# Three uses of two PSUM banks in another order: a state-space stage on one Trainium2 core

## What was changed

The banks' order was: z2, z3; output product; main 0 and 1; main 2 and 3. It becomes: z2, z3; main 0 and 1; output product; main 2 and 3. So main 0 and 1 wait for z2 and z3 to be copied, the output product waits for the convolutions of main 0 and 1, and main 2 and 3 wait for the output to be taken. The slots of nearly all of this work are set anew on PE, ScalarE and VectorE.

```diff
-        PE_OUT, PE_Z, PE_MAIN, PE_DELTA, PE_BC, PE_NEXT, PE_TURN = (3, 6), (0, 1), (5, 8, 13, 16), 31, 32, (34, 40), (46, 47, 51, 54)
-        ACT_Y, ACT_OUT, ACT_Z, ACT_MAIN, ACT_SILU = 2, (13, 18), (8, 9), (18, 20, 24, 29), 33
-        ACT_RAW, ACT_SOFT, ACT_BC, ACT_NEXT, ACT_XN, ACT_TURN = (36, 38, 41, 44), 46, 42, (52, 53), (51, 53, 55, 59), (62, 63)
-        DVE_OUT, DVE_CONV, DVE_RSTD, ACT_KEEP = (33, 62), (17, 18, 27, 29), 40, 5
+        PE_OUT, PE_Z, PE_MAIN, PE_DELTA, PE_BC, PE_NEXT, PE_TURN = (4, 6), (0, 3), (2, 3, 14, 15), 31, 32, (37, 38), (44, 46, 47, 52)
+        ACT_Y, ACT_OUT, ACT_Z, ACT_MAIN, ACT_SILU = 2, (14, 19), (8, 10), (8, 12, 24, 26), 33
+        ACT_RAW, ACT_SOFT, ACT_BC, ACT_NEXT, ACT_XN, ACT_TURN = (36, 40, 43, 45), 46, 41, (47, 49), (48, 50, 53, 56), (60, 61)
+        DVE_OUT, DVE_CONV, DVE_RSTD, ACT_KEEP = (16, 18), (7, 10, 26, 29), 33, 5
...
                 elif use in ("main0", "main1"):
                     if c == 0:
                         pe.wait_ge(S["h_set"], int(use[4]) + 1)
-                    elif c == 1:
-                        pe.wait_ge(S["z_copied"], int(use[4]) + 3)
                     else:
-                        pe.wait_ge(S["out_added"], (c - 2) * 2 + int(use[4]) + 1)
-                elif use in ("main2", "main3", "bc", "delta"):
-                    pe.wait_ge(S["conv_done"], c * MD + ("main2", "main3", "bc", "delta").index(use) + 1)
+                        pe.wait_ge(S["z_copied"], (c - 1) * MD + int(use[4]) + 3)
+                elif use in ("main2", "main3"):
+                    if c < 2:
+                        pe.wait_ge(S["conv_done"], c * MD + int(use[4]) - 1)
+                    else:
+                        pe.wait_ge(S["out_added"], (c - 2) * 2 + int(use[4]) - 1)
+                elif use in ("bc", "delta"):
+                    pe.wait_ge(S["conv_done"], c * MD + ("bc", "delta").index(use) + 3)
...
                 elif use in ("out0", "out1"):
-                    if c + 1 < CHUNKS:
+                    if c + 2 < CHUNKS:
+                        pe.wait_ge(S["conv_done"], (c + 2) * MD + int(use[3]) + 1)
+                    elif c + 1 < CHUNKS:
                         pe.wait_ge(S["z_copied"], (c + 1) * MD + int(use[3]) + 3)
...
+                    if c + 1 < CHUNKS and k in PE_MAIN[0:2]:
+                        project(c + 1, PE_MAIN.index(k))
                     if c and k in PE_OUT:
                         out_product(c - 1, PE_OUT.index(k))
                     if c + 1 < CHUNKS:
-                        if k in PE_MAIN:
+                        if k in PE_MAIN[2:4]:
                             project(c + 1, PE_MAIN.index(k))
```

## What the kernel has to compute

```python
# x: (4, 1024, 256); inner width 512, 16 states per channel
h  = layernorm(x) * (1 + ca) + sa
x_main, z = split(h @ W_in)                      # 512 + 512 columns
x_conv = silu(causal_depthwise_conv(x_main, conv_w, conv_b))   # 4 taps
delta_raw, B_in, C_in = split(x_conv @ W_x)      # 1 + 16 + 16 columns
delta = softplus(delta_raw * dt_w + dt_b)
h_t = exp(delta * A) * h_{t-1} + (delta * x_conv) * B_in       # a scan over time
y = sum_n(h_t * C_in) + D * x_conv
x = x + ga * ((y * silu(z)) @ W_out)
```

## Where the time went without the edit

| | before |
|---|---|
| median of 3 runs | 3205.35 us (3204.8 to 3205.85) |
| profiled execution: time / span | 3207.55 us / 3205.8 us |
| granted TensorE clock, mean | 0.917 of full speed |
| PE busy | 2630.8 us (82%) |
| VectorE (DVE) busy | 2032.4 us (63%) |
| ScalarE (ACT) busy | 1157.7 us (36%) |
| GpSimd (POOL) busy | 1084.1 us (34%) |

### Profiler output for the unedited kernel

How to read it: one execution, slowest core, us unless ns; L and a number is a source line. 1 busy time by engine, 2 the same in 40 slices (tenths; PEclk the granted TensorE clock), 3 DMA queues, 4 the chain that set the end, 5 groups by cost and what they waited for, 6 DMA issues and landing times. The chain is left out here.

```text
span 3205.8 us, 37476 instructions
## 1 busy us (share of the span) xinstructions
PE 2630.8 (82%) x11376; PEld 1721.3 (54%) x11377; DVE 2032.4 (63%) x4180; ACT 1157.7 (36%) x2271; POOL 1084.1 (34%) x475
## 2 busy tenths in 40 slices
PE   6788888888886329998599999989999999299970
PEld 3233333343333317775377767776767777277760
DVE  4999999999997302221676677757785676311126
ACT  4556656656652102222133323323432333011110
POOL 1698899899893340000210010021020001100016
PEclk8899999999997559999799999999999999599995
DMA  4454554555552521112200000000000000234424
GB/s 153 153 169 154 184 181 159 177 168 169 176 185 94 196 107 59 60 59 85 65 17 1 1 19 3 9 28 19 1 27 1 1 1 27 78 103 134 128 88 145
DMA packets 150091, 287.15 MB, mean 90 GB/s; under 512 B 16124, under 2 KB 101420, under 8 KB 149164
## 3 DMA queue, kind: packets, MB, share of 16 engines
q1 hardware_dynamic: 137100, 249.54, 24.3%
q0 software_dynamic: 12288, 33.57, 3.3%
q10 hardware_dynamic: 544, 2.10, 0.2%
HBM read 219.30 MB, written 61.65 MB: 88 GB/s over the span
## 5 line engine op out<-in xcount | busy, mean ns | idle before, releaser
L675 POOL TENSOR_TENSOR dbx<-u,b_all 128x2048 f32<-128x2048 f32 x128 | 577.6, 4527 | 109.5 <-DVE u L749 52.1
L415 PE MATMUL y_ps<-hc,ident 128*128 128x512 f32 x768 | 406.4, 647 | 121.7 <-DVE hc L829 120.5
L568 ACT ACTIVATE da_ps<-delta,a_neg 128x512 f32<-128x512 f32 x512 | 346.5, 689 | 329.4 <-DVE hc L829 322.8
L1802 ACT COPY at_pt<-at_pt_ps 128x512 f32<-128x512 f32 (+3 forms) x384 | 171.3, 481 | 502.2 <-PE at_pt_ps L1692 500.9
L1558 POOL DMA_INDIRECT at_y<-outs,slot_of x64 | 62.6, 979 | 820.3 <-DVE x L1842 457.9
L415 PEld LDWEIGHTS y_ps<-hc,ident 128*128 128x128 f32 x768 | 139.8, 199 | 348.1 <-DVE hc L829 252.4
L1704 PE MATMUL at_o_ps<-at_pt,at_v 128*128 128x128 f32 x2304 | 299.9, 275 | 2.9 <-DVE at_attn L2011 2.9
L1681 PE MATMUL at_s_ps<-at_qk 128*128 128x512 f32 (+3 forms) x768 | 291.5, 489 | 5.0 <-DVE at_v L1987 3.1
L1588 POOL DMA_INDIRECT slots<-at_r_rows,slot_of x64 | 63.6, 994 | 670.8 <-DVE slot_of L1940 652.5
L1704 PEld LDWEIGHTS at_o_ps<-at_pt,at_v 128*128 128x128 f32 x2304 | 277.4, 192 | 11.7 <-issue 11.3
L1792 ACT ACTIVATE at_probs<-at_s_ps,at_small 128x128 f32<-128x128 f32 (+7 forms) x256 | 191.5, 748 | 232.9 <-DVE at_small L1998 232.7
(11 more groups left out here) (280 smaller groups left out, 4582.1 us busy)
## 6 DMA issues: line engine op xcount, KB each, us to landing
b_all<-bc_rows SPq DMA_DIRECT2D x128, 512.0 KB, 4.6
c_all<-bc_rows SPq DMA_DIRECT2D x128, 512.0 KB, 4.9
e_w<-L_ffn_w SPq DMA_DIRECT2D x32, 512.0 KB, 6.7
slots<-zeros SPq DMA_DIRECT2D x40, 256.0 KB, 5.4
e_xs<-slots SPq DMA_DIRECT2D x16, 640.0 KB, 5.7
outs<-e_ys SPq DMA_DIRECT2D x16, 640.0 KB, 4.0
slots<-zeros SPq DMA_DIRECT2D x24, 384.0 KB, 6.3
w<-L_ffn_W SPq DMA_DIRECT2D x24, 384.0 KB, 9.0
```

The lines of the kernel that those rows point to most:

```text
L415: mm = nc.tensor.matmul(y_ps[par][:], sh.ident[:], hc[:, at % RING_H, :], start=False, stop=last)
L568: nc.scalar.activation(da_ps[s % RING_DA][:], delta[:, c % 2, m, :], ACT.Exp, scale=sh.a_neg[:, m, n:n + 1]).then_inc(S["da_ready"], 1)
L675: nc.gpsimd.tensor_tensor(dbx[:, at % RING_DBX], pair, rows, ALU.mult).then_inc(S["dbx_ready"], 1)
L1802: nc.scalar.copy(pt[:, n % 2, half * CT:half * CT + m, :], pt_ps[half][:, 0:m, :]).then_inc(S[f"copied{half}"], 1)
```

## On the chip

The kernel needs nearly the same time, 0.35% more.

The changed kernel takes 3216.55 us (median of 9 runs, 3214.06 to 3222.26) against 3205.85 us (median of 9, 3204.74 to 3209.41) for the kernel before: 10.7 us slower, ratio 1.0035 with a 95% interval of 1.0024 to 1.0045. Both profiles show the same number of instructions.

A forecast was written before the change was run, and what follows sets the result against it. VectorE was taken to bound the state-space stage, so only its idle time could be saved. 3205.4 + 14 (first tap) + 4.4 (statistics) - 1.5 (own scans' waits) = about 3222 us, range 3211 to 3229; slower given 0.87.

The forecast's parts named there:

- leading term: Slot 7, first tap of main 0's convolution: VectorE waits 1.9 us per chunk for z2's copy, project and scaling; about 14 us.
- The extra 0.2 us: Same wait in slot 7: about 0.2 us more where the next chunk starts a batch and its tail is copied too.
- VectorE sets the pace: State-space stage: VectorE is busy 129.39 of 130 us, so moving PE work can save only VectorE's idle time.
- the 10.4 us: VectorE's idle time inside the eight chunks put down to ScalarE's decays, about 10.4 us, beside 2.6 us behind PE.
- Second term: Statistics (0.74 us) moved from slot 33 to 16: in six chunks 0.74 us more wait for slot 34's decay, 4.4 us.
- everything else: Remaining places: softplus at slot 46 next to nothing; own scans' waits for PE may fall 1 or 2 us; summed as -1.5.
- Main 1, the output product and main 2 and 3 arrive in time: Later bank work, output product about 5 us of PE per pair: should arrive in time by the same reckoning.
- The strongest way to the other side: Earlier main projections cut queueing, slot 7's wait is absorbed, most of 13 us idle goes: about 3198; faster given 0.06.

## Looking back

### Why the prediction was right, and where its sum was off

Forecast was 3222 us (3211 to 3229), slower; measured 3216.6 against 3205.9 before. The direction and the leading term held; the sum was 6 us too high.

**The main cause: VectorE waits in front of the first tap of main 0's convolution.** The stage works off its tokens in chunks of 64 slots. Main 0 is the first block of the projection for the next chunk, z2 a gate block of this one; both now use the same PSUM bank, one right behind the other. The forecast was 1.9 us of wait a chunk and about 14 in all. Measured: seven waits of 1.84 or 1.85 us, 12.9 us, none before. ScalarE copies z2 out of the bank, PE projects main 0 into it (1.98 us), ScalarE copies (0.59) and scales it (0.76), and VectorE, whose first tap was moved into slot 7, stands at the end of the line. The extra 0.2 us for chunks whose next one starts a batch did not appear. What the forecast did not say is that ScalarE stands as well (1.99 us), so that the next decay, which VectorE needs for its next scan, is late too. With VectorE's taps alone put later, the 12.9 us of waits went, 8.3 us came back in front of the scan of slot 9 and more behind it, and the kernel took 3216.2 us; with ScalarE's take of main 0 moved one slot back as well, it took 3205.4 us, the time of the kernel before.

**VectorE sets the pace, so only waits of VectorE count.** Held in the main: it was busy for 125.44 us of a stretch of 130 in which it had been busy for 129.39, and the span grew by 9.1 us with 3.2 us less VectorE work. But busy time can change too, as below. And the 10.4 us that the forecast took for waits behind ScalarE's decays were misread: 5.1 of them, 1.1 to 1.4 us in every second chunk, ended 0.10 to 0.12 us behind a product of GpSimd, but 0.4 to 0.7 us behind ScalarE's last decay.

**Second term: two statistics taken out of the hole behind the silu block, forecast 4.4 us.** These two short VectorE instructions had stood in slot 33, where VectorE must wait for ScalarE anyway. Measured 3.95: in six chunks 1.06 to 1.14 us of wait where there had been 0.40 to 0.48. With both pairs of statistics put back, and nothing else, the kernel took 3208.1 us.

**The term that was mis-sized: everything else, forecast as 1.5 us of gain.** It was about 7 us in the two traces. The gains:

- The own scans' waits for PE (2.6 us; own scans are those whose product GpSimd makes) are all gone.
- In three chunks the wait for GpSimd's product at slot 16 (3.8 us) is gone. Six taps of about 0.74 us that had stood in slot 17 and behind now lie ahead of it, which would give GpSimd the time. In the last chunk, which has no taps, the wait stays (1.34 us before, 1.47 after). This is read from the timelines; no run tests it alone.
- The wait at the end of the stage is 1.0 us shorter. There PE's first eight matmuls took 3.53 us at a fallen clock in the profile before and 1.99 at full clock in this one. The other runs show now one and now the other with the same code there, so as far as they show, this is chance.
- In chunk 0 the last step of the normalisation had taken 3.34 us in slot 40 and took 0.18 us in slot 33. The forecast counted waits alone, and the profile books this time as work. With this step alone put back the kernel took 3219.8 us, 3.2 more than the changed kernel; that is within the scatter of the runs, but the 3.34 us stand in the trace again.

Against these stands a loss that the forecast lacked: seven waits of 0.4 to 0.5 us (3.0) for GpSimd's first product of a chunk. The second pair of statistics had stood in slot 62 and had given GpSimd this time; back in its place, six of the seven waits went. Adding up: 12.9 for the tap, 3.0 for GpSimd, 4.0 for the silu hole and 0.8 in the last chunk, less 2.6, 3.8, 1.0, 3.2 and 0.5 (chunk 0's waits around the normalisation) is 9.6, where the stage grew by 10.2; 0.6 us stay unexplained.

**Main 1, the output product and main 2 and 3 arrive in time.** Held in the changed kernel, whose VectorE was late itself. With ScalarE's take and VectorE's taps later and the statistics back, in one kernel, it took 3205.5 us and not the 3197 that the two savings add up to: own scans waited 6.2 us for PE, whose output product has to wait for a convolution (2.16 us) and then ran in five chunks at a granted clock that had fallen to half.

**The strongest way to the other side (the wait is absorbed and most idle time goes, 3198 us)** did not come: PE's projection cannot start before z2 is copied, and that copy stands behind VectorE's own scans, so no earlier finish elsewhere shortens the chain. That the new order with better places would be faster than the old one is not shown; the best placing tried equals it.

### What to carry to other kernels

When a step is moved up to the moment at which its buffer comes free, write the whole chain from that moment down to the bounding engine with durations from rows, and ask of every engine in it whether it stands in line: an in-order engine that waits for the result delays its next piece of work as well, and one more piece in front of that wait costs nothing. Small work on the bounding engine is worth most where the engine would wait anyway; when it is moved away from such a hole, the hole opens again. Such savings need not add up: here the statistics seem to cover one hole or the other. And a wait is only worth explaining once its releaser is checked: if the engine that the profile names had ended its work half a microsecond before, look for another input of the same instruction that ended just then.

### What the runs showed of the hardware

A short VectorE instruction took eighteen times the 0.18 us that it takes elsewhere, without any wait in the profile. In the kernel before, 24 elements a partition (L768) took 3.34 us beside a GpSimd product (L684) of two SBUF tensors:

```profile
162.04 4.51 POOL L684 TENSOR_TENSOR own_h<-own_h,c_all 128x2048 f32<-128x2048 f32 x1 [0.58 <-DVE own_h L812]
...
163.24 3.34 DVE L768 SCALAR_TENSOR_TENSOR off<-mean,rstd 128x24 f32<-128x24 f32 x1
```

It ends at 166.58 and the product at 166.55. In the changed kernel the same instruction starts at 151.83, where GpSimd runs nothing, and takes 0.18 us. The Trainium skill, "SBUF — State Buffer", section "Who interferes with whom", says that a VectorE instruction with two SBUF inputs contends with a GpSimd instruction that reads SBUF, and that the one that comes second is blocked for the whole of the other. The trace agrees: both inputs (`mean` and `rstd`) lie in SBUF, and it ended 0.03 us behind the product. VectorE's scans and products by C read one input from PSUM and kept their 1.2 and 0.67 us beside GpSimd. Such a cost stands in the busy time, so a list of waits doesn't show it.

The same happened to other steps of 24 elements near 80 us, where a small chain of them runs just as GpSimd starts a product of `u` and `b_all`, 4.5 us long. Which step was caught hung on tenths of a microsecond. In the changed kernel the product started at 80.93 and ended at 85.47; the step started at 81.15, took 4.38 us and ended at 85.53. In the kernel before, another step of that chain took 4.54 us. With VectorE's taps alone put later, the product started at 79.40, when the chain's last step (79.32) was already under way, and every step took 0.18 to 0.20 us. With ScalarE's take moved too, the one caught (4.36 us, ended 0.03 us behind the product) has only one tensor input, `dif`; so two inputs are not needed for it. A reciprocal of 24 elements took its usual 0.29 us beside a product (162.91).

TensorE's granted clock fell from 1.00 to 0.50 in the midst of the stage, for about 3.4 us in the stretches shown, behind an idle gap of about 2 us, and in one chunk but not in another with the same gap (eight matmuls took 2.92 us behind a gap of 2.16 us with the taps and ScalarE's take later and the statistics back, 1.97 us behind 2.16 us with the taps and the take alone). In the second of these kernels each of three falls went with 0.3 us of VectorE's wait, in the first each of five with about 1.4 us. At the stage's end VectorE does wait for PE's output: the wait there was 9.8 and 10.5 us in the two profiles in which the first eight matmuls of that product took 1.99 us, and 11.5 to 13.3 in the five in which they took 3.17 to 3.78.
